# Scattering expert results into a zeroed HBM array: adding to the rows, or writing them

## The edit

The scatter of the result rows of the 64 experts adds each row to what is in `y0`, where it wrote the row before. `y0` still gets its zeros first, in both kernels, so that the sum is the row itself. Row numbers within one scatter, and over all 64, are distinct. The second mixture's scatter is as it was.

```diff
             def scatter(e):
                 pool_e.wait_ge(y_sb, e + 1)
-                pool_e.indirect_dma_start(y0, bass.IndirectOffsetOnAxis(row0[:, e:e + 1], 0), yb[:, e % YB, :], None,
+                pool_e.indirect_dma_start(y0, bass.IndirectOffsetOnAxis(row0[:, e:e + 1], 0), yb[:, e % YB, :], None, compute_op=ALU.add,
                                           bounds_check=T * K0 - 1, oob_is_err=False).then_inc(y_out[e % YB], 16)
```

## The program it belongs to

```python
E, K, F = (64, 8, 192)       # experts, experts per token, hidden width
C = 128                      # rows that an expert takes at most
# T = 512 tokens of D = 256, float32
topk_w, topk_ids = jax.lax.top_k(probs, K)
pos = jnp.cumsum(onehot, axis=0)[jnp.arange(N), flat_e] - 1
x_buf = jnp.zeros((E * C + 1, x.shape[1]), x.dtype).at[idx].set(x[tok])
xb = x_buf[:E * C].reshape(E, C, -1)
g = jnp.einsum('ecd,edf->ecf', xb, w_gate)
u = jnp.einsum('ecd,edf->ecf', xb, w_up)
h = jax.nn.silu(g) * u
y = jnp.einsum('ecf,efd->ecd', h, w_down).reshape(E * C, -1)
contrib = y[safe] * (flat_w * valid.astype(flat_w.dtype))[:, None]
routed = jax.ops.segment_sum(contrib, tok, num_segments=T)
```

## Where the time went without the edit

| | before |
|---|---|
| median of 3 runs | 478.89 us (478.84 to 481.03) |
| the profiled execution | 476.32 us, span 474.5 us |
| busy over the span | PE 384.6 us, DVE 216.0, ACT 150.3, POOL 197.3 |
| POOL L422, gathers `xg<-rows,tok` | 64, mean 1,019 ns |
| POOL L427, scatters `y<-yb,row` | 64, mean 1,009 ns; median from issue to landing 6.6 us |
| SP L381, zero fill `y<-pool` | 1 of 4,096 KB, 22.6 us to landing |
| first and last scatter start | 123.5 and 281.7 us |

### One profiled run, no edit

The page is one execution under the profiler, slowest core; times in us unless marked ns, Lnnn a source line. Parts: engine busy times, 40 slices in busy tenths (PEclk is TensorE's granted clock), DMA queues, the critical chain, the costliest instruction groups (busy, mean ns, idle before and its releaser), DMA issues.

```text
span 474.5 us, 6552 instructions
## 1 busy us (share of the span) xinstructions
PE 384.6 (81%) x2008; PEld 301.0 (63%) x2008; DVE 216.0 (46%) x618; ACT 150.3 (32%) x463; POOL 197.3 (42%) x201
## 2 busy tenths in 40 slices
PE   3489997778999999999999960077249999999990
PEld 2348874455777777777777730065139999999980
DVE  0578995774466665444444324955711111011012
ACT  1029994522222222222222220063105232332310
POOL 3020000007777777777777630000055555555210
PEclk9779997979999999999999995596559999999995
DMA  7999926602999999999322138000199999999604
GB/s 216 355 340 284 295 71 212 198 1 79 269 307 283 290 309 305 301 288 279 127 76 73 53 117 336 17 0 1 46 341 382 363 329 321 306 319 335 220 1 133
DMA packets 38622, 101.78 MB, mean 214 GB/s; under 512 B 7331, under 2 KB 14241, under 8 KB 34236
## 3 DMA queue, kind: packets, MB, share of 16 engines
q1 hardware_dynamic: 24048, 50.67, 34.8%
q0 software_dynamic: 12240, 47.66, 30.5%
q10 hardware_dynamic: 2300, 3.03, 1.9%
HBM read 90.17 MB, written 16.25 MB: 224 GB/s over the span
## 4 chain that ended last, share of the span: by engine, by line
PE 70%; DVE 14%; DMA 7%; ACT 4%; issue 3%; SPq 1%; POOL 0%; DVEq 0%; POOLq 0%; ACTq 0%
PE bank L826 17%; PE bank L843 12%; PE bank L952 12%; PE bank L962 11%; PE bank L835 3%; PE bank L816 3%; DVE pool L1079 3%; DVE h L1242 2%; DMA pool<-tok_w 2%; PE bank L676 2%; PE bank L713 2%; PE bank L651 2%; DMA wall<-y 1%; DVE stats L991 1%; PE bank L666 1%
## 5 line engine op out<-in xcount | busy, mean ns | idle before, releaser
L422 POOL DMA_INDIRECT xg<-rows,tok x64 | 65.2, 1019 | 98.4 <-DVE tok L1169 79.2
L826 PE MATMUL bank<-wall,pool 128*128 128x384 f32 x256 | 93.3, 487 | 0.0
L427 POOL DMA_INDIRECT y<-yb,row x64 | 64.6, 1009 | 25.9 <-issue 14.7
L843 PE MATMUL bank<-wall,hidT_bvec 96*128 96x256 f32 x256 | 65.9, 379 | 0.5 <-ACT hidT_bvec L597 0.5
L843 PEld LDWEIGHTS bank<-wall,hidT_bvec 96*128 96x128 f32 x256 | 48.4, 189 | 21.0 <-ACT hidT_bvec L597 0.7
L952 PE MATMUL bank<-pool,wall 128*128 128x128 f32 x480 | 57.4, 279 | 0.0
L952 PEld LDWEIGHTS bank<-pool,wall 128*128 128x128 f32 x480 | 56.3, 196 | 0.1
L1195 DVE TENSOR_TENSOR pool<-bank,pool 128x192 f32<-128x192 f32 x64 | 22.9, 358 | 73.2 <-ACT pool L591 73.2
L638 ACT ACTIVATE pool<-bank,b1j 128x128 f32<-128x128 f32 x120 | 34.1, 368 | 65.3 <-PE bank L952 64.9
L826 PEld LDWEIGHTS bank<-wall,pool 128*128 128x128 f32 x256 | 43.6, 190 | 17.1 <-issue 0.2
L962 PE MATMUL bank<-wall,pool 128*128 128x256 f32 x240 | 54.1, 379 | 0.0
(11 more groups left out here) (199 smaller groups left out, 500.9 us busy)
## 6 DMA issues: line engine op xcount, KB each, us to landing
wall<-gate_up SPq DMA_DIRECT2D x64, 384.0 KB, 6.2
wall<-down SPq DMA_DIRECT2D x64, 192.0 KB, 10.1
y<-pool SPq DMA_DIRECT2D x1, 4096.0 KB, 22.6
pool<-y SPq DMA_DIRECT2D x2, 1024.0 KB, 9.9
rows<-a ACTq DMA_DIRECT2D x2, 512.0 KB, 5.9
xg<-rows,tok POOLq DMA_INDIRECT x64, 6.7
y<-yb,row POOLq DMA_INDIRECT x64, 6.6
pool<-b ACTq DMA_DIRECT2D x1, 1024.0 KB, 4.4
```

The lines of the kernel that those rows point to most:

```text
L422: pool_e.indirect_dma_start(xg[:, e % XG, :], None, rows0, bass.IndirectOffsetOnAxis(tok0[:, e:e + 1], 0), bounds_check=T - 1, oob_is_err= ...
L427: pool_e.indirect_dma_start(y0, bass.IndirectOffsetOnAxis(row0[:, e:e + 1], 0), yb[:, e % YB, :], None, bounds_check=T * K0 - 1, oob_is_er ...
L826: ins = nc.tensor.matmul(ps[e % 2][:, 0:2 * F0], xTs[:, e % 2, k, :], ring_gu[u][:, k * 2 * F0:(k + 1) * 2 * F0], start=(k == 0), stop=(k ...
L843: ins = nc.tensor.matmul(ps[4 + e % 2][:, 0:D], hidT[:, e % 2, tile(k)], ring_dn[e % SLOTS][:, k * D:(k + 1) * D], start=(k == 0), stop=(k ...
```

## Forecast, written ahead of the run

The prediction took GpSimd's queue, without spare time beside TensorE, to bound the expert stage. It summed 479 + 3.5 (scatter instructions) + 2 (last landing) + 1 (remaining lateness) to about 486 us, range 479.3 to 510.

## On the chip

Run time went up by 6.5%.

With the adding scatter the kernel takes 510.04 us (509.5 to 510.56), against 479.1 us before: slower by a factor of 1.065 (95% interval 1.0623 to 1.0677), or 30.9 us.

A forecast was written before the change was run, and what follows sets the result against it.

The forecast's parts named there:

- What bounds the stage: Expert stage: GpSimd's queue, 2.65 us from scatter to scatter, has no spare time beside TensorE's 2.59 us per expert.
- about 7 us of lateness at its last pair: GpSimd before the change, worked back from after the last gather: about 7 us late at its last scatter and gather.
- The size of GpSimd's extra time: GpSimd's instruction for each scatter: 0.2 us more, over 52 pairs 10.4 us, less 7 us hidden, 3 to 4 us.
- a third thing to describe per row: GpSimd's scatter instruction, 1.02 us before: adding gives it a third thing to describe for each row.
- the hidden part: Eight result buffers cover 20.7 us less a scatter's landing, so about 7 us more GpSimd lateness would be hidden.
- the lateness of 14 us: GpSimd's remaining lateness, worked off over the last 12 experts at about 1.1 us each; perhaps 1 us stays.
- its other direction: Half a microsecond more per scatter, or transfers long enough to free result buffers late, give 505 us or more.
- The landing of the last scatter: On the path to the end, 3.47 us before; reading the target rows makes it perhaps 2 us longer.
- Longer transfers made up by the weight slots: DMA engines, full in mid-stage, nearly idle behind it: 24 weight slots loaded ahead should mostly make up longer transfers.

## Review

### Why the direction was right and the size wrong

**The main cause.** The instruction with which GpSimd issues a scatter takes 1.59 us when it adds and 1.01 us when it writes. GpSimd issues one scatter and one gather for each of 64 experts, and before the change it needed 2.65 us for them where TensorE needs 2.59 us for an expert: it had no spare time. With 3.24 us it sets the pace. From its first scatter at 123.2 us, 52 rounds of scatter and gather and 11 steps of scatters alone give 123.2 + 52 x 3.24 + 11 x 1.86 = 312.1 us for the start of the last; it was 312.7, against 281.7 before. That is 31.1 us, and the median rose by 30.9 (479.1 to 510.0). That it is GpSimd's time and not the adding in memory was shown from both sides, but for the last 2.3 to 3.7 us: with writing scatters and scratch fills that hold GpSimd at 3.20 us a pair, the kernel took 506.5 us, and its last scatter started at 312.5 us; with adding scatters whose row numbers all lie outside the array, so that no row is moved, it took 507.4 us (one execution). Nor is the longer instruction a sign of full DMA engines: it took 1.59 us where their share was 1.02 and where it was 0.34.

**What bounds the stage: right.** The prediction took GpSimd's queue for the resource without slack, from a scatter-to-scatter time of 2.65 us beside TensorE's 2.59 us, and named about 7 us of lateness at its last pair and about 7 us that the eight result buffers still hide. In the trace of the kernel before the lateness behind the last pair is 8.1 us (result copied at 253.04, its scatter started at 261.13), of which 0.8 us are there when GpSimd waits as well. Most of it does not come from falling behind: 5.4 us were there at the first scatter. With every second scatter adding, the arithmetic of the queue gave 491 us, and 491.0 were measured.

**The size of GpSimd's extra time: the step that failed.** The prediction put 0.2 us per scatter on it, an estimate with no row behind it. Its own premise, a third thing to describe per row, would have given 0.5 us in proportion to the other two (half of 1.02). It is 0.58 us (1,588 less 1,009 ns), or 0.59 in the pair (3.24 less 2.65). The sum turns on this term more than in proportion, since the hidden part is subtracted once: 52 x 0.2 = 10.4 less 7 left 3.4 us, while 52 x 0.59 = 30.7 less 7 leaves 23.7. And the lateness of 14 us, which was to be worked off at 1.1 us per expert, is worked off at 2.59 less 1.86 = 0.73 us, 8.8 us over 12 experts, so that 5 us stay and not 1. With these and no longer landing the same sum reads 479 + 23.7 + 5.2 = 508 us. The text held this case as its other direction, half a microsecond more for 505 us and above, but the forecast of 486 us went by 0.2.

That 508 is so near is in part luck, for the trace divides the delay otherwise. TensorE's last result was copied 21.3 us later (302.2, 280.9), and the last scatter started 10.5 us after it, where it had been 0.8. The lateness at the last pair was 21.8 us and not 14, because the eight buffers come free at GpSimd's pace once it rules: 8 x 3.24 = 25.9 us, less 3.7 us for a landing and 0.4 us for the copy.

The Trainium skill, "DMA: Bandwidth & Descriptors", section "Anatomy of one DMA — SWDGE (gpsimd) path", calls descriptor generation small and variable and says that many descriptors can be emitted before the incremental cost shows up. By that, the adding form would cost GpSimd about nothing more, and the time would hardly have moved. This trace disagrees for a queue that is already full: one instruction for 128 slots takes 1.01 us, and the adding form 1.59 us, as much with no row moved.

**The landing of the last scatter: wrong on the path, though the transfer is longer.** 2 us more were put on it for reading the target rows. It took 3.62 us, against 3.47. But the two landings lie in different company. Before, a load of 1,024 KB for the next stage was on its way at the same time; with the last scatter 31 us later, that load had landed. In stretches alike, an adding scatter lands in 3.7 us and a writing one in 2.3. And with only the last 12 scatters adding, so that the last still met that load, it took 5.92 us.

**Longer transfers made up by the weight slots: right.** In the stretch where only gathers and scatters run, 240 to 280 us, the DMA engines were busy for 0.34 of the time with adding and 0.20 with writing at nearly the same pace. Per expert that is 0.34 x 3.24 = 1.10 us against 0.20 x 3.20 = 0.64 us of all 16 engines. So an adding scatter does cost the engines about 0.46 us more, but the stage could bear it: in the stretch 200 to 220 us their share was 0.87, where it had been 1.02 before.

**The wait that points the wrong way.** In the kernel after, VectorE waits 76.1 us for scatters to land, the fourth longest row of its table of waits. With 16 result buffers in place of 8 that wait was gone, and the kernel took 510.2 us all the same; TensorE waited for gathered rows then, 27.7 us in place of 23.6. With writing scatters and the larger scratch fill, VectorE's wait was there too, 60.6 us, though nothing was added. The scatters were issued late. The time from issue to landing doesn't settle this by itself: its median over the kernel had fallen (5.4 us, 6.6 before), since the DMA engines were full for less of the stage, while in stretches alike it had grown (3.7 us, 2.3 before). What settles it is to bring GpSimd to the same pace without the transfers in question.

**What stays open.** From the first sum over the read-back rows to the end of the span, the adding kernel took 183.8 us and the kernel before 181.5 us (from 324.26 and 293.05 us), although the code is the same there. The granted clock of TensorE in the 52 us that follow was 0.60 against 0.63, and in the next 35 us 0.82 against 0.86. Worked out from these shares, that is 54 us at the lower of its two levels (1.2 GHz) against 48. With 16 result buffers, all scatters adding, it was much the same: 183.4 us, at 0.60 and 0.81. In the five other kernels this part took 181.5 to 182.1 us, at 0.63 and 0.84 to 0.86, also where every second or the last 12 scatters added. So the 2.3 us go with the clock, and with kernels in which all 64 scatters add rows; why is not shown. Each figure is of one profiled execution, and the unchanged kernel alone spread from 476.3 to 481.4 us. Where no row was moved, the execution ended 2.6 us before that of the adding kernel, 0.3 us of it by the end of the last landing and 2.3 us in this part. With the larger scratch fills it ended 3.3 us before, 1.5 us by the last landing and 1.8 us here.

### What to carry to other kernels

Before you put a cost on an instruction of GpSimd that issues DMAs, compare the time of a full round on its queue with that of the engine that seems to bound the stage. Busy shares hide it: GpSimd was 42% busy over the whole span and 74% within the stage (120.0 us of the 162 from 119 to 281), and yet had no time left there until its last gather, since its 0.30 us between two instructions are not counted as busy. Before you read the landing of a DMA from two profiles, take both from stretches with the same load. And where the cost of a new form of an instruction has no row, work the sum out for several sizes, since past the hidden part each tenth of a microsecond is multiplied by the number of rounds, here 52, which makes 5 us.

### What the runs showed of the hardware

- An indirect scatter of 128 slots that adds takes GpSimd 1.59 us in the mean (1.55 to 1.77 in the kernel after), one that writes 1.01 us (0.98 to 1.02 in the kernel before). Whether rows are moved doesn't matter: with all row numbers out of bounds it took 1.59 us too.
- Where the DMA engines are little used, between 240 and 258 us, such a scatter lands 3.7 us after the start of its instruction when it adds, 2.7 us when it adds and moves no row, and 2.3 us when it writes.
- Each adding scatter has 96 packets more in the records (12 of them: 13,392 packets on the queue; 64: 18,384; none: 12,240), also where no row is moved. The bytes in the records don't grow: 47.67 MB against 47.66.
- The gather beside it takes 1.04 us in place of 1.02 us, and the gap of 0.30 us between two such instructions stays. A scratch fill put ahead of a scatter partly fits into that gap: a fill of 0.54 us lengthened the round by 0.41 us.
